# Expert tiles fetched as rows of 514 numbers in one load each, and three ScalarE copies moved ahead of gate roundings, in a Mamba and mixture-of-experts kernel

**Profiler page.** The page is one execution under the profiler, slowest core; times in us unless marked ns, Lnnn a source line. Parts: engine busy times, 40 slices in busy tenths (PEclk is TensorE's granted clock), DMA queues, the critical chain, the costliest instruction groups (busy, mean ns, idle before and its releaser), DMA issues. The chain is left out here.

```text
span 1626.2 us, 31982 instructions
## 1 busy us (share of the span) xinstructions
PE 1488.7 (92%) x10240; PEld 1226.9 (75%) x10240; DVE 1190.4 (73%) x2774; ACT 716.1 (44%) x1388; POOL 483.3 (30%) x485
## 2 busy tenths in 40 slices
PE   6799999999999999999999998999999997888876
PEld 4578787878787887778787887888878876766654
DVE  6769687968796878787877877787878685445454
ACT  4554545445454545444444545454545441122221
POOL 1211313131313131313131313122222126566565
PEclk9799999999999999999999999999999996989898
DMA  4010303030303030302111111202020106677775
GB/s 149 7 46 4 102 1 105 2 105 1 105 2 106 1 105 1 107 1 73 33 56 51 50 56 45 63 34 72 30 75 24 56 24 191 198 239 251 231 240 167
DMA packets 97745, 130.50 MB, mean 80 GB/s; under 512 B 13005, under 2 KB 84176, under 8 KB 97426
## 3 DMA queue, kind: packets, MB, share of 16 engines
q1 hardware_dynamic: 77874, 75.34, 15.2%
q0 software_dynamic: 19680, 52.79, 9.1%
HBM read 75.31 MB, written 53.81 MB: 79 GB/s over the span
## 5 line engine op out<-in xcount | busy, mean ns | idle before, releaser
L1169 POOL DMA_INDIRECT xs_dram<-xn,pos x128 | 126.6, 989 | 457.6 <-DVE pos L976 423.5
L826 DVE SCALAR_TENSOR_TENSOR xc<-yout,convs,xc 128x511 f32<-128x511 f32 (+2 forms) x192 | 143.8, 749 | 86.2 <-ACT xc L686 81.7
L826 DVE SCALAR_TENSOR_TENSOR xc<-proj,convs,xc 128x511 f32<-128x511 f32 (+2 forms) x192 | 143.8, 749 | 83.2 <-ACT xc L686 78.7
L1226 POOL DMA_INDIRECT out_x<-fac,pos x136 | 135.4, 996 | 88.3 <-DVE fac L1147 51.0
L512 PEld LDWEIGHTS level<-fac 64*128 64x128 f32 x1792 | 112.9, 193 | 54.1 <-issue 54.1
L1155 POOL TENSOR_SCALAR var_eps<-mv 128x8 f32<-128x8 f32 x16 | 7.2, 447 | 467.4 <-DVE mv L800 467.4
L1169 POOL DMA_INDIRECT rs_dram<-res,pos x128 | 122.9, 960 | 51.7 <-issue 37.8
L512 PE MATMUL level<-fac 64*128 64x64 f32 x1792 | 128.5, 284 | 1.6 <-DVE gm L867 1.6
L668 ACT ACTIVATE fac<-stage,a_col 128x384 f32<-128x384 f32 x192 | 109.3, 580 | 39.9 <-PE stage L484 36.9
L446 PE MATMUL stage<-wx,xc 128*128 128x129 f32 x1024 | 120.5, 279 | 2.6 <-ACT xc L693 2.6
L446 PEld LDWEIGHTS stage<-wx,xc 128*128 128x128 f32 x1024 | 117.5, 194 | 4.8 <-issue 3.0
(11 more groups left out here) (182 smaller groups left out, 3771.4 us busy)
## 6 DMA issues: line engine op xcount, KB each, us to landing
xn<-xs_dram SPq DMA_DIRECT2D x136, 128.5 KB, 2.8
fac<-rs_dram SPq DMA_DIRECT2D x136, 128.0 KB, 3.3
xn<-in_x SPq DMA_DIRECT2D x16, 1024.0 KB, 7.8
res<-in_x SPq DMA_DIRECT2D x16, 1024.0 KB, 5.6
out_x<-fac,pos POOLq DMA_INDIRECT x136, 3.2
xs_dram<-xn,pos POOLq DMA_INDIRECT x128
rs_dram<-res,pos POOLq DMA_INDIRECT x128, 2.4
xc<-in_ew SPq DMA_DIRECT2D x1, 2048.0 KB, 11.3
```

What stands on the lines that cost most here:

```text
L826: ins = dve.scalar_tensor_tensor(out_c[:, s:L], unit_bank[u % 4][:, 0:L - s], convs[:, c, DC - 1 - s:DC - s], out_c[:, s:L], ALU.mult, ALU ...
L1169: pool.indirect_dma_start(dst, bass.IndirectOffsetOnAxis(ap=pos[pair.par][:, q:q + 1], axis=0), rows_sb[:, q, :], None).then_inc(sent, 16)
L1226: pool.indirect_dma_start(out[:, :], bass.IndirectOffsetOnAxis(ap=tok_i[r], axis=0), rs_t[r], None, bounds_check=T - 1, oob_is_err=False). ...
```

**Old kernel.**

- median of 3 runs (lowest to highest): 1621.77 us (1618.98 to 1628.04)
- the profiled execution: its own time, its span: 1627.96 us, 1626.2 us
- TensorE matmul busy: 1488.7 us (92%)
- VectorE busy: 1190.4 us (73%)
- ScalarE busy: 716.1 us (44%)
- GpSimd busy: 483.3 us (30%)
- DMA packets, bytes: 97745, 130.50 MB
- mean granted TensorE clock: 0.952 of full speed

**Reference program.**

```python
xn = _layernorm(x, axis=-1)                      # x: [32, 512, 256]
# Mamba
x_in, z = split(einsum('bld,ed->ble', xn, W_in), 2)          # 512 channels each
xc = silu(causal_conv4(x_in) + conv_b)
ssm = einsum('bld,ed->ble', xc, W_x); Bm, Cm = ssm[..., :64], ssm[..., 64:128]
dt = softplus(ssm[..., -1]); A = -exp(A_log)
h = exp(A * dt_t) * h + x_t[:, :, None] * (B_t[:, None, :] * dt_t); y_t = einsum('bds,bs->bd', h, C_t)
mamba = einsum('bld,od->blo', (y + xc * D) * silu(z), W_out)
# experts
sel = argmax(softmax(xn @ gate_w + gate_b))
moe = (xn @ expert_w[sel]) + expert_b[sel]
return x + mamba + moe
```

**Patch.** The two DRAM tensors become one, `row_dram`, with rows of 514 numbers: the normalized row with its token number, and then the row of input plus Mamba with one number that is zero. Both scatters write half rows of it, at 2*pos and 2*pos+1, so each now has 257 numbers. Two experts share one region of T + 256 rows, the odd one growing down from its end (`sign`). A tile is one load into one buffer, issued when the output scatter of the buffer's tile before has landed; the first 16 loads stand behind the wait for the last scatters, ahead of which the loads of normalized rows stood before. The pads take 9 DMAs in place of 18. On VectorE there is one more multiplication and one more position per pair, and a somewhat longer table of tiles. On ScalarE the copy of the turned logits goes ahead of the gate rounding (0, 2), the copy of B and the first exponential ahead of (1, 2).

```diff
+ROW_W = 2 * XS_W
-    CAP = T + P
-    DUMMY = E * CAP
+    DUMMY = E // 2 * (T + 2 * P)
-    xs_dram = nc.dram_tensor("xs_dram", [NR, XS_W], F32, kind="Internal").ap()
-    rs_dram = nc.dram_tensor("rs_dram", [NR, DM], F32, kind="Internal").ap()
+    row_dram = nc.dram_tensor("row_dram", [NR, ROW_W], F32, kind="Internal").ap()
+    half_rows = row_dram.rearrange("n (h w) -> (n h) w", h=2)
...
-        res = sb("res", [P, QB, DM])
+        res = sb("res", [P, QB, XS_W])
...
-        xs_t = [xn[r // QB][:, r % QB, :] for r in range(TILE_RING)]
-        rs_t = [fac_flat[:, r * DM:(r + 1) * DM] for r in range(TILE_RING)]
+        row_t = [(xn_all, fac_flat)[r // QB][:, r % QB * ROW_W:(r % QB + 1) * ROW_W] for r in range(TILE_RING)]
+        rs_t = [v[:, XS_W:XS_W + DM] for v in row_t]
...
-            for r in range(TILE_RING):
-                load_xs(row[r], r)
-
             for par in range(2):
                 sp_eng.wait_ge(rs_sent[par], 16 * QB * (NPAIR // 2))
             for r in range(TILE_RING):
-                load_rs(row[r], r)
+                load_rows(row[r], r)
             for first in range(TILE_RING, NT, TILE_GROUP):
                 row = of_tiles(mybir.EngineType.SP, 0, first, NR - P)
                 for t in range(first, first + TILE_GROUP):
-                    sp_eng.wait_ge(t_turned, t - TILE_RING + 1)
-                    sp_eng.wait_ge(t_tok, t - TILE_RING + 1)
-                    load_xs(row[t - first], t % TILE_RING)
                     sp_eng.wait_ge(out_sent[t % TILE_RING], t // TILE_RING * 16)
-                    load_rs(row[t - first], t % TILE_RING)
+                    load_rows(row[t - first], t % TILE_RING)
...
                 if do_cd:
                     gated_high(n, 0, 1), gated_high(n, 1, 1)
-                    gated_high(n, 0, 2), gated_high(n, 1, 2)
                 if do_ab:
                     staged(m, B_LGT, lg_two[:, :, :, :].rearrange("p j a e -> p (j a e)"), bank(m, B_LGT)[:, 0:QB * HALF])
+                if do_cd:
+                    gated_high(n, 0, 2)
+                if do_ab:
                     staged(m, B_BT, bt[:, :], bank(m, B_BT)[:, :])
                 for e in range(12):
-                    if do_cd and e in (3, 5):
-                        gated_high(n, e // 4, 3)
+                    if do_cd and e in (1, 3, 5):
+                        gated_high(n, int(e != 3), 2 + (e > 1))
...
-                dve.tensor_copy(rt[:, :], cs[:, :, QB - 1]).then_inc(counted, 1)
+                dve.tensor_tensor(rt[:, :], cs[:, :, QB - 1], sign, ALU.mult).then_inc(counted, 1)
...
+                after(dve, counted, m.count(1, 1))
+                ch.did(dve.tensor_tensor(cs[:, :, :], cs[:, :, :], sign.unsqueeze(2).to_broadcast([P, E, QB]), ALU.mult))
...
-                dve.tensor_copy(pos[m.par][:, :], posf[:, :]).then_inc(pos_ready, 1)
+                dve.tensor_scalar(pos[m.par][:, :], posf[:, :], 2.0, None, ALU.mult).then_inc(pos_ready, 1)
+                dve.tensor_scalar(pos_res[m.par][:, :], posf[:, :], 2.0, 1.0, ALU.mult, ALU.add)
...
-                dve.wait_ge(xs_got[r], got)
-                dve.wait_ge(rs_got[r], got)
+                dve.wait_ge(row_got[r], got)
```

More of the change, by code:

```diff
@@ L44 @@
 SOFTPLUS = 14
-ROUTE = 11
+ROUTE = 12
 HALF = 32
@@ L154, in banks @@
             return [ctx.enter_context(nc.psum_tensor(f"{name}{i}", [P, 512], F32)) for i in range(2)]
-        xn = [sb(f"xn{i}", [P, QB, XS_W]) for i in range(2)]
+        xn_all = sb("xn_all", [P, 2 * QB * XS_W])
+        xn = [xn_all[:, i * QB * XS_W:(i + 1) * QB * XS_W].rearrange("p (q d) -> p q d", d=XS_W) for i in range(2)]
         stats = sb("stats", [P, QB, 6])
@@ L201, in mamba_moe @@
         posf = sb("posf", [P, QB])
-        pos = [sb(f"pos{i}", [P, QB], I32) for i in range(2)]
+        pos, pos_res = ([sb(f"{v}{i}", [P, QB], I32) for i in range(2)] for v in ("pos", "pos_res"))
         win_hi = sb("win_hi", [P, KD, 2 * DI], F32R)
@@ L227, in mamba_moe @@
         tok0 = [rows[:, 136:144], rows[:, 144:152]]
-        pad_row = rows[:, 152:160]
+        pad_row, sign, first_row, row_step, row_back = (rows[:, c:c + E] for c in range(152, 152 + 5 * E, E))
         gm_flat, fac_flat = (v[:, :, :].rearrange("p a n -> p (a n)") for v in (gm, fac))
@@ L263, in mamba_moe @@
         tmp = free_early[:, E * DM:E * DM + 15 * E]
-        zero = free_early[:, E * DM + 15 * E:E * DM + 15 * E + XS_W]
-        xs_t = [xn[r // QB][:, r % QB, :] for r in range(TILE_RING)]
-        rs_t = [fac_flat[:, r * DM:(r + 1) * DM] for r in range(TILE_RING)]
+        zero = free_early[:, E * DM + 15 * E:E * DM + 15 * E + ROW_W]
+        row_t = [(xn_all, fac_flat)[r // QB][:, r % QB * ROW_W:(r % QB + 1) * ROW_W] for r in range(TILE_RING)]
+        rs_t = [v[:, XS_W:XS_W + DM] for v in row_t]
         xt_t = [xt_flat[:, r * DM:(r + 1) * DM] for r in range(4)]
@@ L282, in mamba_moe @@
         a_exp, table_sent, table_loaded = map(sem, ("a_exp", "table_sent", "table_loaded"))
-        xs_got = [sem(f"xs_got{r}") for r in range(TILE_RING)]
-        rs_got = [sem(f"rs_got{r}") for r in range(TILE_RING)]
+        row_got = [sem(f"row_got{r}") for r in range(TILE_RING)]
         out_sent = [sem(f"out_sent{r}") for r in range(TILE_RING)]
@@ L319, in _ @@
             sp_eng.dma_start(xn[1][:, :, 0:DM], x_pair[1]).then_inc(x_loaded[1], 16)
-            sp_eng.dma_start(res[:, :, :], x_pair[0]).then_inc(res_loaded, 16)
+            sp_eng.dma_start(res[:, :, 0:DM], x_pair[0]).then_inc(res_loaded, 16)
             def pair_loads(n):
@@ L328, in pair_loads @@
                 after(sp_eng, rs_sent[n.par], n.visits(16 * QB, 16 * QB))
-                sp_eng.dma_start(res[:, :, :], x_pair[n.i * 2 + n.off + 1]).then_inc(res_loaded, 16)
+                sp_eng.dma_start(res[:, :, 0:DM], x_pair[n.i * 2 + n.off + 1]).then_inc(res_loaded, 16)
             with sp_eng.Fori(0, NPAIR // 2 - 1) as i:
@@ L334, in _ @@
             after(sp_eng, rs_sent[0], 16 * QB * (NPAIR // 2))
-            sp_eng.dma_start(res[:, :, :], x_pair[NPAIR - 1]).then_inc(res_loaded, 16)
+            sp_eng.dma_start(res[:, :, 0:DM], x_pair[NPAIR - 1]).then_inc(res_loaded, 16)
             sp_eng.wait_ge(table_ready, 1)
@@ L350, in _, with load_rows @@
                 sp_eng.wait_ge(xs_sent[par], 16 * QB * (NPAIR // 2))
[L351 to L357, removed]
+            sp_eng.wait_ge(pads_sent, 16 * (E + 1))
+            def load_rows(row, r):
+                sp_eng.dma_start(row_t[r], row_dram[bass.ds(row, P), :]).then_inc(row_got[r], 16)
             row = of_tiles(mybir.EngineType.SP, 0, 0, NR - P) + of_tiles(mybir.EngineType.SP, 0, TILE_GROUP, NR - P)
-            for r in range(TILE_RING):
-                load_xs(row[r], r)
             for par in range(2):
@@ L637, in turn_tile @@
             def turn_tile(t):
-                pe.wait_ge(xs_got[t % TILE_RING], t // TILE_RING * 16 + 16)
-                ps, x_t = turned[t % 4], xs_t[t % TILE_RING]
+                pe.wait_ge(row_got[t % TILE_RING], t // TILE_RING * 16 + 16)
+                ps, x_t = turned[t % 4], row_t[t % TILE_RING]
                 pe.transpose(ps[:, 0:P], x_t[:, 0:P], ident[:, :])
@@ L893, in add_residual @@
                     after(dve, res_loaded, n.count(16, 16))
-                r = res[:, 2 * o:2 * o + 2, :]
+                r = res[:, 2 * o:2 * o + 2, 0:DM]
                 dve.tensor_tensor(r, y_bank[o][:, :].rearrange("p (q d) -> p q d", q=2), r,
@@ L1091, in _, with on_tiles @@
             ch.k = 3
[L1092 to L1095, removed]
+            ones_row, cnt, ntf, end, start, off = (tmp[:, k * E:(k + 1) * E] for k in range(6))
+            past, active, steps, offs = (tmp[:, k * E:(k + 2) * E].rearrange("p (c e) -> p c e", e=E) for k in (6, 8, 10, 12))
+            row, column, slope = (tmp[:, 14 * E + k:14 * E + k + 2] for k in (0, 2, 4))
             tile_p = tok0[0][:, 0:2]
+            wide = [P, 2, E]
+            def on_tiles(v):
+                return v.unsqueeze(1).to_broadcast(wide)
             dve.wait_ge(pos_ready, NPAIR)
@@ L1102, in _ @@
             dve.tensor_tensor(pad_i[:, :], base[:, :], pad_row, ALU.add).then_inc(pads_ready, 1)
+            ch.did(dve.tensor_tensor(cnt, cnt, sign, ALU.mult))
+            ch.last()
             ch.did(dve.tensor_scalar(cnt_i[:, :], cnt, float(P - 1), None, ALU.add))
@@ L1108, in _ @@
             ch.last()
-            ch.did(dve.tensor_scalar(gap, ntf, float(-P), float(CAP), ALU.mult, ALU.add))
             ch.did(dve.tensor_tensor_scan(end, ones_row, ntf, 0.0, ALU.mult, ALU.add))
             ch.last()
-            wide = [P, 2, E]
-            ch.did(dve.tensor_tensor(past, tile_p.unsqueeze(2).to_broadcast(wide), end.unsqueeze(1).to_broadcast(wide),
-                                     ALU.is_ge))
+            ch.did(dve.tensor_tensor(start, end, ntf, ALU.subtract))
+            ch.did(dve.tensor_tensor(past, tile_p.unsqueeze(2).to_broadcast(wide), on_tiles(end), ALU.is_ge))
             ch.last()
```

(48 more changed lines are left out.)

**Outcome.** New time over old: 0.966, so faster.

The changed kernel took 1568.72 us (1567.88 to 1570.29), the kernel before 1621.12 us beside it: a ratio of 0.966 (0.964 to 0.968), 52 us less. The forecast was 1593 us, 29 us less.

What follows compares the result with a forecast made beforehand. TensorE was taken to bound the pair loop; the tiles had a GpSimd scatter floor of about 173 us, the rest mostly waiting for VectorE's sums. Sum: 1621.8 - 17 (order) - 16 (loads) + 4 (later start) = about 1593 us, range 1567 to 1613.

Steps and rivals of the forecast that it cites:

- half of a wait of 33 us for loads: Expert tiles: one load instead of two halves issues and enlarges packets, saving half the transposes' 33.4 us wait, 16 us.
- 27 us of waiting for the copy of the logits: Pair loop: copies fill ScalarE's idle time, most of TensorE's 27.1 us wait can go; 17 us taken as saved.
- Larger packets: Expert tiles: one load of 514 numbers makes larger packets, counted with halved issues in the 16 us saving.
- GpSimd's scatters as the floor of the tiles, 173 us: Tail of some 235 us, 136 tiles: scatters occupy GpSimd 135.4 us plus 37.3 us of issue, about 173 us.
- 4 us lost at the start of the tiles: Start of the tail: tiles are no longer fetched before the last scatter, costing 4 us.
- The extra VectorE operations for positions and signs: Pair loop: the added VectorE operations are small and sit off TensorE's path; no time counted.
- The strongest way to no gain: Output products wait on VectorE nearly all 27 us, loads delay transposes as before: about 1622 us; chance within 0.5%: 0.09.

**Why the prediction was right in its direction and wrong in its size.**

The forecast was 29 us less; measured were 52 us less (1621.12 to 1568.72 us). Two causes make it up: the tiles, whose limit was the time that SyncE spent on issuing loads (28 us: the changed kernel with ScalarE's old order took 1593.25 us where the kernel before took 1620.88), and the order of ScalarE's copies (24.5 us: 1593.25 to 1568.72). The forecast had 12 us for the tiles (16 less, 4 more) and 17 us for the order.

- *The tiles: half of a wait of 33 us for loads, 16 us.* This step failed, and it is the larger miss. The forecast took one wait of TensorE (33.4 us ahead of one pair of banks) as the size of what the loads cost, and took half of it, without a reason for the half. It saw that the issues would be halved, but did not work out the pace that they set. All engines waited in a ring, and the one that never waited for an output scatter was SyncE: sixteen issues at 0.54 us and 4.8 us of register loads, 13.3 us for 8 tiles. With one load a tile this is about 9 us by the same rates, less than the 8 x 1.29 = 10.3 us of GpSimd's scatters, so the pace passes from the one to the other. For the 112 tiles behind the first 24, which went at GpSimd's pace before as well, that makes an estimate of (13.3 - 10.3) / 8 x 112 = 42 us. Measured from the first output scatter to the end were 35.8 us less (220.0 to 184.2), and the later start takes 3.1 of them back. Two runs bear SyncE out: with two loads for a tile the kernel took 1605.86 us, and with one load but the registers loaded twice, which moves not a byte more of the tiles, 1599.12 us, against 1568.72.

- *The order: 27 us of waiting for the copy of the logits, of which 17 us would be saved, as the output products would then wait for VectorE's low parts.* That the copies fill ScalarE's idle time and the 27.1 us go was right. What came in their place was not as forecast: the low parts cost only 3.5 us more (7.2 to 10.7), while waits for ScalarE's exponentials rose from 4.4 to 11.6 us and new ones for its copy of B took 5.6. In sum these waits fell by 10.8 us, less than 17. The order gave 24.5 us all the same, because of a term that the forecast left at nothing: behind 12 of the 15 waits of 1.8 to 1.9 us TensorE ran for some microseconds at 1.2 GHz (granted clock 0.51 in one such stretch, 1.00 throughout the same part of the changed kernel). With the old order and TensorE kept busy with unneeded matmuls during the wait the clock read 1.00 and the kernel took 1580.75 us, 12.5 us less than without them (7.6 us of it in the pairs, by the profiles of these two runs); the remaining 12.0 us to the changed kernel are the waiting itself. So the forecast's 17 us were too much for the waiting alone and too little for the order.

- *Larger packets.* The forecast named them beside the halved issues as what helps the loads. They gave next to nothing: with one load for a tile in pieces of 1028 bytes the kernel took 1570.06 us, 1.3 us more than with 2056.

- *GpSimd's scatters as the floor of the tiles, 173 us.* Right: after the change they run back to back through most of the stretch, 184.2 us from the first to the end. The forecast had this floor in hand and still took only 16 us of what lay above it.

- *4 us lost at the start of the tiles, because no load goes ahead of the last scatters.* Right in size: 3.1 us (13.1 in place of 10.0 us from the last residual scatter to the first output scatter).

- *The extra VectorE operations for positions and signs are off the path.* Nothing speaks against it, though no run takes them out alone: with the old order of copies, and these operations in place, a step took 83.31 us against 83.84 before.

- *The strongest way to no gain*, output products that wait for VectorE and loads that are late as before, did not come: the output products' waits for the low parts are 10.7 us in all, 7.1 of them in the last pair, as before, and with one load a tile SyncE came to wait for output scatters (37.5 us in all) in place of being late.

**What to carry to other kernels.**

When every engine in a ring waits for another, look for the one that does not: the queue of the engine that issues the DMAs is an engine too, and its time here was issues and register loads, not bytes. Time a group of its issues, start to start, and compare it with the other engines' time for the same group; the gain from relieving it ends where the next one begins. And an idle gap of TensorE in a loop can have two prices, the gap and the slower matmuls behind it: look at the same matmul's duration some microseconds later, in several rounds of the loop.

**What the runs showed of the hardware.**

A load of 128 rows with an address from a register took SyncE 0.54 us from issue to issue with 128 pieces of 1028 bytes ((1437.02 - 1428.88) / 15) and about the same, 0.57 us, with 128 pieces of 2056 ((4.30 - 0.33) / 7, with the registers loaded twice); with 256 pieces of 1028 bytes it took 0.76 us. The registers were dear. In the kernel before, the loads by sequencers (PEldq is TensorE's; nanoseconds: least, median, most):

```profile
L293 PEldq TENSOR_LOAD <-tile_i x129: 295/312/2211, 1371.4 to 1606.1; - x129
...
L293 SPq TENSOR_LOAD <-tile_i x17: 1667/2000/2445, 1380.1 to 1596.0; - x17
```

The Trainium skill, page "DMA: Bandwidth & Descriptors", section "Latency and other measured facts", gives about 600 ns as the floor of such a load; here the load of a single value took 312 ns in the median (129 loads by TensorE's sequencer), so the measurement decides.

The stretch at half clock was not tied to the idle gap in a fixed way. Behind the gap shown above the first matmuls still ran at 2.4 GHz for 1.8 us; behind three of the 15 gaps of before, and behind eight of 15 with the old order put back, the clock did not fall at all in the 9 us that followed. Kernels without the gap in the loop and with little waiting in the tiles also scattered less, which fits this, though no run isolates it: the four runs of the changed kernel lie within 2.4 us, those with the old order within 7.9 us.
